# Two groups of low-rank columns split earlier, and one norm on GpSimd two tiles later

**Profiler page.** How to read it: one execution, slowest core, us unless ns; L and a number is a source line. 1 busy time by engine, 2 the same in 40 slices (tenths; PEclk the granted TensorE clock), 3 DMA queues, 4 the chain that set the end, 5 groups by cost and what they waited for, 6 DMA issues and landing times.

```text
span 787.1 us, 10870 instructions
## 1 busy us (share of the span) xinstructions
PE 761.2 (97%) x3708; PEld 633.2 (80%) x3708; DVE 541.9 (69%) x740; ACT 333.8 (42%) x591; POOL 319.2 (41%) x289
## 2 busy tenths in 40 slices
PE   2799999999999999999999999999999999999998
PEld 2698999988888888888888888888888888888886
DVE  7898899699847995588855997479936998420001
ACT  5786854444344324343344433343243433422221
POOL 6597555274322642154421733245411642212121
PEclk9999999999999999999999999999999999999999
DMA  8455410242005300143005220053004200010001
GB/s 262 146 180 177 129 61 1 78 150 96 0 1 187 94 13 1 53 134 107 0 0 166 74 53 0 3 184 107 0 0 125 88 0 0 0 54 0 1 1 54
DMA packets 34462, 54.68 MB, mean 69 GB/s; under 512 B 7968, under 2 KB 10016, under 8 KB 34432
## 3 DMA queue, kind: packets, MB, share of 16 engines
q1 hardware_dynamic: 34288, 54.32, 22.0%
q10 hardware_dynamic: 144, 0.00, 0.0%
HBM read 45.89 MB, written 8.42 MB: 69 GB/s over the span
## 4 chain that ended last, share of the span: by engine, by line
PE 86%; DVE 8%; ACT 2%; issue 2%; DMA 1%; POOL 0%; DVEq 0%; ACTq 0%; POOLq 0%
PE y L1558 14%; PE acc L1575 14%; PE acc L1574 14%; PE acc L1573 14%; PE y L1557 14%; PE y L1555 14%; DVE past L1090 2%; DVE st L1079 1%; PE acc L1497 1%; DVE den L1173 1%; DVE den L1166 1%; DMA wq_dn<-in_q_dn 0%; DVE dn_lo L1059 0%; DVE kv L1104 0%; DVE den L1125 0%
## 5 line engine op out<-in xcount | busy, mean ns | idle before, releaser
L622 POOL TENSOR_TENSOR h_lo<-relu,h_hi 128x512 fp32r<-128x512 f32 (+1 forms) x137 | 176.5, 1289 | 367.5 <-ACT relu L858 344.3
L852 ACT ACTIVATE h_hi<-y,bias_up 128x512 fp32r<-128x512 f32 (+1 forms) x144 | 92.1, 639 | 318.9 <-PE y L1558 317.2
L1558 PE MATMUL y<-n_hi,up_lo 128*128 128x512 f32 (+1 forms) x576 | 215.0, 373 | 0.0
L1575 PE MATMUL acc<-h_lo,dn_hi 128*128 128x512 f32 (+1 forms) x576 | 213.3, 370 | 0.0
L1557 PE MATMUL y<-n_lo,up_hi 128*128 128x512 f32 (+1 forms) x576 | 213.2, 370 | 0.0
L1573 PE MATMUL acc<-h_hi,dn_hi 128*128 128x512 f32 (+1 forms) x576 | 212.3, 369 | 0.7 <-POOL h_lo L622 0.7
L1574 PE MATMUL acc<-h_hi,dn_lo 128*128 128x512 f32 (+1 forms) x576 | 212.6, 369 | 0.0
L1555 PE MATMUL y<-n_hi,up_hi 128*128 128x512 f32 (+1 forms) x576 | 212.6, 369 | 0.0
L1557 PEld LDWEIGHTS y<-n_lo,up_hi 128*128 128x128 f32 x576 | 108.7, 189 | 21.8
L1573 PEld LDWEIGHTS acc<-h_hi,dn_hi 128*128 128x128 f32 x576 | 108.3, 188 | 21.1 <-POOL h_lo L622 0.9
L1574 PEld LDWEIGHTS acc<-h_hi,dn_lo 128*128 128x128 f32 x576 | 108.3, 188 | 21.0
(11 more groups left out here) (158 smaller groups left out, 732.3 us busy)
## 6 DMA issues: line engine op xcount, KB each, us to landing
vin<-in_ctx_t SPq DMA_DIRECT2D x28, 256.0 KB, 4.8
mix<-in_x_t SPq DMA_DIRECT2D x24, 256.0 KB, 3.3
x_odd<-in_x_t SPq DMA_DIRECT2D x16, 256.0 KB, 3.4
out<-x_even SPq DMA_DIRECT2D x16, 256.0 KB, 5.4
out<-x_odd SPq DMA_DIRECT2D x16, 256.0 KB, 5.6
wq_up<-in_q_up SPq DMA_DIRECT2D x12, 256.0 KB, 3.5
wq_dn<-in_q_dn SPq DMA_DIRECT2D x12, 256.0 KB, 3.7
bc<-scratch SPq DMA_DIRECT2D x6, 512.0 KB, 4.4
```

What stands on the lines that cost most here:

```text
L622: nc.gpsimd.tensor_tensor(h_lo[s][:, part], relu[:, relu_columns(js, i)], h_hi[s][:, part].bitcast(F32), ALU.subtract).then_inc(hlo_done, 1)
L852: nc.scalar.activation(h_hi[s][:, part], y1[i % 2][:, cols], ACT.Relu, bias=bias_up[:, i:i + 1]).then_inc(hhi_done, 1)
L1558: last = nc.tensor.matmul(y1[i % 2][:, cols], up_lo[:, k, cut], n_hi[:, k, cols], start=False, stop=(k == KT - 1))
L1575: last = nc.tensor.matmul(bank, dn_hi[:, i, cut], lo, start=False, stop=(i == HT - 1), skip_group_check=js != ALL)
```

**Starting point.**

| | before |
|---|---|
| median of three runs | 790.62 us |
| profiled execution, its own time | 788.97 us |
| its span in the trace | 787.1 us |
| TensorE (PE) busy | 761.2 us, 97% |
| VectorE (DVE) busy | 541.9 us, 69% |
| ScalarE (ACT) busy | 333.8 us, 42% |
| GpSimd (POOL) busy | 319.2 us, 41% |

**Task.**

```python
x = x + _wkv(time_decay, time_first, _layernorm(x), ctx_2048)

def ffn(x1):                                 # x1 = _layernorm(x)
    w_up = dequant4bit(w_up_q, w_up_scale).T
    y1 = x1 @ w_up + b_up + x1 @ w_up_lora_a @ w_up_lora_b
    x2 = relu(y1)
    w_down = dequant4bit(w_down_q, w_down_scale).T
    return x2 @ w_down + b_down + x2 @ w_down_lora_a @ w_down_lora_b

x = x + ffn(_layernorm(x))
```

**Patch.** The splits of the second and third group of columns (1 and 2) on ScalarE move ahead of the weight copies and the norm that precede the first pass; before, they stood behind the norm's copies and behind the first hidden tile. Their subtractions on VectorE move to both sides of the norm ahead of the first pass; before, they stood behind the first denominator of the second pass and between two blocks of statistics. GpSimd's `ln1(3, ALL)` moves from behind hidden tile 8 of the second pass to behind tile 10. No operation is added or dropped.

```diff
                 hidden_lo(1, SECOND, i)
                 if i in (0, 3, 6):
                     wkv(2, ALL, i // 3 + 1)
-                if i == 8:
+                if i == 10:
                     ln1(3, ALL)
...
             exp_k(2)
             exp_k(3)
+            cols_split(1)
+            cols_split(2)
             weight_hi(3)
             weight_centre(5)
             norm(0, FIRST, acc, FIRST[:1])
             for k in range(KT):
                 norm_hi(0, FIRST, k, n_bank[k])
             exp_scaled(1, SECOND, 0)
-            cols_split(1)
             weight_centre(6)
...
                     weight_centre(n + 4)
-                if i in (0, 4):
-                    cols_split(i // 4 + 2)
+                if i == 4:
+                    cols_split(3)
                 if i == 1:
...
             norm_stats(0, FIRST, acc)
             weight_lo(1)
+            cols_lo(1)
             norm(0, 1, acc)
+            cols_lo(2)
             for k in range(KT):
                 norm_lo(0, FIRST, k, n_bank[k])
             weight_lo(2)
             weight_lo(3)
             denominator(1, SECOND, 0)
-            cols_lo(1)
...
             prepare_dn(3)
-            cols_lo(2)
             stats1(2, ALL, tokens1[2:], range(2, 4))
```

**Forecast.** From about 31 us TensorE hardly waits, so the end moves only by TensorE gaps that disappear and by the start before it. 0.68 + 0.7 = about 1.4 us off 790.62 us gave 789.2 us, range 787.7 to 790.8 us.

**Effect.** New time over old: 0.9964, so close to no change.

The changed kernel took 787.23 us (median of seven runs, 786.46 to 787.32), the one before 789.96 us beside it (789.13 to 790.85): ratio 0.9964, 95% interval 0.9955 to 0.9973, so about 2.8 us less. The profiled execution took 787.31 us of its own time, with a span of 785.1 us.

A forecast was written before the change was run, and what follows sets the result against it.

The forecast's parts named there:

- The start does not move: Ahead of the first pass: ScalarE's two 0.62 us splits and VectorE's subtractions, 0.68 to 0.89 us, fit into idle time.
- The first subtraction, that of the second group of columns, counts for nothing: At 35.48 us: the next weight part starts 0.75 us sooner, but the following one already waits 0.47 us for ScalarE.
- The second subtraction, that of the third group, brings the gap of 1.39 us, and what is behind it, sooner by its own 0.68 us: At 51.76 us: VectorE has no real pause until TensorE's gap at 60.67 us, so everything behind comes 0.68 us sooner.
- The wait for GpSimd's low part vanishes with the norm two tiles later, 0.7 us: Second pass: the hidden tile's low part goes before the norm, saving TensorE 0.7 us; the norm's row is not needed sooner.
- Nothing gives it back: Behind the saved gaps TensorE is busy to the end, so the sum of about 1.4 us stays.

**Why the prediction was right in its places and wrong in its size.**

The forecast was 789.2 us, 1.4 us less than before; it came to 787.23 us, 2.7 us less by the medians, below the range given. Of the 2.0 us between, 0.7 us lie in the starting point: 790.62 us was the median of three runs of the kernel before, and over seven it is 789.96 us. The other 1.3 us lie in the saving, nearly all in one term.

The main cause of the outcome is that one subtraction of 0.68 us, taken out of VectorE's list in the first pass, brought the weight part that TensorE waited for 2.1 us sooner, about half of it (1.1 us) because two operations behind it no longer met large operations of GpSimd. Putting that subtraction alone back into the changed kernel moved the ratio to the kernel before from 0.9964 to 0.9989, some 2.0 us, and brought TensorE's wait of 1.39 us back. The rest, 0.9 us, is the later norm on GpSimd: alone it gave 0.9989 of the time before (0.9980 to 0.9998).

- **The start does not move: right.** The two early splits on ScalarE and subtractions on VectorE fitted into idle time ahead of the first pass; VectorE's wait ahead of the normalizing fell from 0.99 to 0.28 us, as the first subtraction filled it, and TensorE's wait there is 1.97 us against 1.96 us.
- **The first subtraction, that of the second group of columns, counts for nothing: right.** TensorE had the next weight tile earlier and then waited longer for the one behind it (1.05 us at 39.58 us in the changed kernel, 0.43 and 0.29 us for the two before). Moved alone, with its split, it gave 1.0003.
- **The second subtraction, that of the third group, brings the gap of 1.39 us, and what is behind it, sooner by its own 0.68 us: this step failed.** The kind was right and the term was too small: it measured 2.1 us in the traces, made of 0.83 us for the operation with its gap, 0.2 us for a scan, and 1.1 us for the product and subtraction of VectorE's residual. Those ran at 0.79 and 1.15 us before because GpSimd's large operations ran on the same stretch, and at 0.43 and 0.42 us once VectorE came earlier against GpSimd's list. I took the durations of before as fixed, and only the removed operation as free. With GpSimd's two operations cut to an eighth of their columns, and nothing taken off VectorE, the same pair took 0.98 us and the kernel 0.9987 of its time before, 1.0 us less. That the 0.83 us are the operation and its gap is read from the traces alone. The trace of before showed the short durations already: the same product and subtraction took 0.43 and 0.42 us at 24.15 and 24.61 us, where GpSimd was idle.

```profile
24.15 0.43 DVE L1154 TENSOR_TENSOR mix<-mix,den 128x256 f32<-128x256 f32 x1
24.61 0.42 DVE L1159 TENSOR_TENSOR x_even<-x_even,mix 128x256 f32<-128x256 f32 x1
```

- **The wait for GpSimd's low part vanishes with the norm two tiles later, 0.7 us: right in kind, a little small.** The matmul at that place came 0.87 us sooner; the wait alone was 0.73 us. The profile lists no wait of TensorE in the changed kernel behind 42.13 us, so nothing that it needed came late with the norm's row.
- **Nothing gives it back: right.** From the matmul at 133.66 us to the end the lead over the kernel before changed by about 0.1 us.

That the product and the subtraction wait for GpSimd rather than work slowly is seen at their ends: whenever one of them started inside a low part or a scaling of GpSimd, it ended 0.28 to 0.29 us after that operation did, whether that one took 1.00 or 1.22 us, or 0.29 us when it was cut. The Trainium skill, page "SBUF — State Buffer", section "Who interferes with whom", says that a VectorE instruction with two inputs in SBUF contends with a GpSimd instruction that reads SBUF, and that whichever issues first blocks the other. This case agrees for GpSimd's large operations: the pair has both inputs in SBUF and took 0.79 and 1.15 us in place of 0.43 and 0.42 us when GpSimd was first; GpSimd's low part took 0.97 us in place of 0.74 us when VectorE was first. VectorE's weight parts, with one input in an accumulator, took 1.28 us for two in both kernels, beside GpSimd's scaling. GpSimd's recorded time alone does not decide it: its small norm's operation on 4 columns is shown from 57.35 to 58.39 us in the changed kernel, and the product that started beside it at 58.10 us took 0.43 us.

How much of the scan's 0.2 us is the same effect was not tried.

**What to carry to other kernels.**

Before you price a saved operation, look whether the operations behind it have their shortest duration: compare each with the same form elsewhere in the trace, and see what GpSimd does beside those that are longer. Taking time off one engine's list moves it against the other's, and a meeting lost or found can be worth more than the operation. And an operation that a DMA queue waits for holds back the loads behind it in that queue, as the run in which the small norm of the first pass came one hidden tile later showed: 0.58 us were won at the gap, the next weight load left 4.5 us later, and the kernel was 0.31% slower.

**What was not expected of the hardware.**

- A wait between VectorE and GpSimd appears in the profile as busy time, not as idle time: the subtraction of 128x256 elements is shown with 0.42 us or with 1.15 us, and no wait is listed for it. Of the 2.6 us by which VectorE's busy time fell, 1.8 us are such waits, of this subtraction and of the product ahead of it.
- The load of the low-rank rows landed so that its first user started between 5.68 and 7.64 us in seven profiles, with the same transfers queued ahead of it. Spans of single profiles differ by that scatter, and by a second one in the first pass: TensorE's matmuls of 128x256 shorten from 0.41 to 0.28 us at 33 us in the trace of before, but only at about 36 us in the one with GpSimd's two operations cut, which falls 0.77 us behind that of before between 30 and 41 us, with the same lists up to there.
